# Expert stage of a two-layer perceiver: blocks of 32 tokens in four column strips

**Profiler page.** How to read it: one execution, slowest core, us unless ns; L and a number is a source line. 1 busy time by engine, 2 the same in 40 slices (tenths; PEclk the granted TensorE clock), 3 DMA queues, 4 the chain that set the end, 5 groups by cost and what they waited for, 6 DMA issues and landing times.

```text
span 2038.0 us, 29893 instructions
## 1 busy us (share of the span) xinstructions
PE 1919.6 (94%) x12286; PEld 1402.8 (69%) x12286; DVE 886.5 (43%) x1994; ACT 803.9 (39%) x1280; POOL 89.7 (4%) x46
## 2 busy tenths in 40 slices
PE   6899999999999889898999999999999987999998
PEld 3576777777777647546768767767766486777776
DVE  6556456456465466530172063054155573121211
ACT  2234534534533615322284374275265351111111
POOL 0000000000000020002100200100200000000000
PEclk9999999999999989998999999999999997999999
DMA  3121121111112240010101100100120003876763
GB/s 141 41 83 47 42 83 47 43 61 69 42 42 73 84 166 1 1 62 21 42 2 43 42 1 24 61 1 22 42 104 24 2 1 130 285 265 240 270 235 125
DMA packets 79795, 158.39 MB, mean 78 GB/s; under 512 B 4928, under 2 KB 5056, under 8 KB 79680
## 3 DMA queue, kind: packets, MB, share of 16 engines
q1 hardware_dynamic: 79680, 156.76, 21.8%
HBM read 154.65 MB, written 2.10 MB: 77 GB/s over the span
## 4 chain that ended last, share of the span: by engine, by line
PE 81%; ACT 10%; DVE 6%; DVEq 1%; issue 1%; DMA 1%; POOL 0%; SPq 0%; ACTq 0%
PE ps L1383 15%; PE ps L1873 6%; PE ps L1758 4%; PE ps L1709 3%; PE ps L1710 3%; PE ps L1711 3%; PE ps L1527 3%; PE ps L1736 3%; PE ps L1499 3%; PE ps L1443 3%; ACT SM L790 3%; PE ps L1475 3%; PE ps L1445 3%; PE ps L1444 3%; PE ps L1737 3%; PE ps L1738 3%
## 5 line engine op out<-in xcount | busy, mean ns | idle before, releaser
L1240 DVE TENSOR_SCALAR_CACHE_REDUCE SM<-ps 128x512 f32<-128x512 f32 x256 | 164.7, 686 | 250.1 <-PE ps L1749 250.1
L1758 PEld LDWEIGHTS ps<-ident,SM 128*128 128x128 f32 x1024 | 110.4, 140 | 56.8 <-issue 30.9
L1383 PEld LDWEIGHTS ps<-xeT,w1r 128*128 128x128 f32 x1152 | 135.4, 195 | 11.7 <-issue 11.7
L1758 PE MATMUL ps<-ident,SM 128*128 128x128 f32 x1024 | 131.7, 278 | 10.3 <-ACT SM L797 9.0
L1383 PE MATMUL ps<-xeT,w1r 128*128 128x128 f32 x1152 | 137.8, 279 | 0.8 <-ACT xeT L844 0.8
L790 ACT ACTIVATE SM<-SM,nb 128x2048 f32<-128x2048 f32 x64 | 128.4, 2012 | 0.0
L1873 PE MATMUL ps<-w2r,hT 128*128 128x512 f32 x288 | 128.1, 592 | 0.0
L797 ACT ACTIVATE SM<-ps 128x512 f32<-128x512 f32 x176 | 94.5, 601 | 47.3 <-PE ps L1758 47.0
L850 ACT ACTIVATE hT<-ps,b1T 128x128 f32<-128x128 f32 x144 | 41.2, 368 | 180.0 <-PE ps L1383 180.0
L959 DVE SCALAR_TENSOR_TENSOR z<-ps,xrs,cK 128x512 f32<-128x512 f32 x64 | 48.0, 750 | 141.7 <-PE ps L1445 141.7
L997 DVE CUSTOM_DVE_ANT_0 SM<-ps,mbias 128x512 f32<-128x512 f32 x128 | 83.5, 687 | 36.7 <-PE ps L1499 35.2
(11 more groups left out here) (331 smaller groups left out, 4060.1 us busy)
## 6 DMA issues: line engine op xcount, KB each, us to landing
w1r<-in_L_ffn_w SPq DMA_DIRECT2D x36, 1024.0 KB, 5.2
w2r<-in_L_ffn_w SPq DMA_DIRECT2D x36, 1024.0 KB, 7.4
rowx<-in_ctx SPq DMA_DIRECT2D x16, 1024.0 KB, 7.5
xTa<-ctx_t SPq DMA_DIRECT2D x8, 1024.0 KB, 5.1
xT_o<-ctx_t SPq DMA_DIRECT2D x8, 1024.0 KB, 5.1
xT<-ctx_t SPq DMA_DIRECT2D x8, 1024.0 KB, 5.1
xT_odd<-ctx_t SPq DMA_DIRECT2D x8, 1024.0 KB, 5.2
Wqkv<-in_L_attn_W_qkv SPq DMA_DIRECT2D x1, 3072.0 KB, 13.7
```

Of the source, the lines that this page charges most:

```text
L1240: dve.tensor_scalar(SM1[:, X1.half(b, g), h, c * X1.CHUNK:(c + 1) * X1.CHUNK], bank(h), 1.0, None, ALU.mult, ALU.max, accum_out=pm[:, h, c ...
L1383: i = pe.matmul(dst, lhs(k), rhs(k), start=(k == 0), stop=(k == KT - 1))
L1758: m = pe.transpose(ps[:, turning(b, n), j * P:(j + 1) * P], SM1[:, X1.half(b, g), h, (4 * q + j) * P:(4 * q + j + 1) * P], ident[:, :])
```

**Starting point.**

| what | value |
|---|---|
| median of 3 runs | 2036.51 us (2034.66 to 2037.81) |
| time of the profiled execution | 2040.15 us |
| its span | 2038.0 us |
| PE busy | 1919.6 us (94%) |
| DVE busy | 886.5 us (43%) |
| ACT busy | 803.9 us (39%) |
| read from HBM | 154.65 MB |
| mean granted clock of PE | 0.974 |

**Task.**

```python
B, S, H, E, DFF = (4, 2048, 512, 8, 2048)   # x itself is (4, 128, 512): 512 tokens
x = hidden_states.reshape(-1, h)
gate_probs = softmax(x @ gate_w.T)
expert_idx = argmax(gate_probs)             # one expert for each token
expert_w = gate_probs[expert_idx]
for e in range(8):
    ye = relu(x @ w1[e] + b1[e]) @ w2[e] + b2[e]     # w1[e] 512 x 2048, w2[e] 2048 x 512
    out = out + where(expert_idx == e, ye * expert_w, 0)
```

**Change tried.** Slots of an expert now begin at a multiple of 32, and a block has 32 tokens (at most 23 blocks). In a block the tokens are the stationary operand and the weights the moving one: the 128 columns of the array are four strips of 32, and four products, one for each strip, write to four groups of 32 partitions of one bank. In the up step strip j holds a quarter of the hidden features; in the down step strip j sums a quarter of the hidden features' contributions, and the four partial sums are added in the mixing product, whose DT has the block's slots four times. All tokens are gathered once, ahead of the loop, into 768 columns. The mixing products accumulate in banks 0 to 3 over the whole loop, and DVE adds them to x at the end. There are eight loops, one for each expert, and each expert's weights are loaded once into one of two buffers, those of experts 0 and 1 without a wait for the routing table. b1 is added by DVE from rows, ReLU is ACT's after the transposition.

```diff
-CH = F // 512
 FT = F // P
-TMAX = T // P + E - 1
+TB = 32
+CT4 = P // TB
+TMAX = T // TB + E - 1
+SL = (TMAX + 1) * TB
+SA = 256
 
...
+        xeT = sb("xeT", [P, SL // TB, KT, TB], f32, moe)
+        xe = sb("xe", [P, KT, TB], f32, moe)
+        hup = sb("hup", [P, D], f32, moe)
+        hT = sb("hT", [P, D], f32, moe)
         ysb = sb("ysb", [P, D], f32, moe)
         yh = sb("yh", [P, D], f32r, moe)
         yl = sb("yl", [P, D], f32r, moe)
-        b2r = sb("b2r", [P, D], f32, moe)
...
+        ring = ExitStack()
+        sb("ring_pad", [P, 10 * D * KT // 2], f32, ring)
+        w1_first = sb("w1_first", [P, KT, F], f32, ring)
+        w2_first = sb("w2_first", [P, FT // 2, D], f32, ring)
+        w1_second = sb("w1_second", [P, KT, F], f32, ring)
+        w2_second = sb("w2_second", [P, FT, D], f32, ring)
+        w2_q2 = sb("w2_q2", [P, CT4, D], f32, ring)
+        ring.close()
+        route = ExitStack()
+        sb("route_pad", [P, 30 * D * KT // 2], f32, route)
+        zmh = sb("zmh", [P, B, D], f32r, route)
+        zml = sb("zml", [P, B, D], f32r, route)
+        Dm = sb("Dm", [P, B, SL], f32r, route)
+        slots = sb("slots", [P, SL], f32, route)
+        route.close()
+        w1b = (w1_first, w1_second)
+        w2b = ((w2_first[:, 0:CT4, :], w2_first[:, CT4:, :], w2_q2[:, :, :], w2_q3[:, :, :]),
+               tuple(w2_second[:, q * CT4:(q + 1) * CT4, :] for q in range(KT)))
+        b1r, b2r = QT[:, 0:2, :], QT[:, 2:4, :]
...
-            sp.wait_ge(es["ring_free"], 1)
-            sp.wait_ge(es["table"], 1)
-            blocks = sp.value_load(tab[0:1, TMAX:TMAX + 1], min_val=1, max_val=TMAX)
+
             w1 = a["L1_ffn_w1"].rearrange("e (k p) f -> e p k f", p=P)
             w2 = a["L1_ffn_w2"].rearrange("e (f p) n -> e p f n", p=P)
-            with sp.Fori(0, blocks) as t:
-                e = sp.value_load(tab[0:1, bass.ds(t, 1)], min_val=0, max_val=E - 1)
-                for c in range(CH):
-                    sp.wait_ge(es["ring_free"], t * CH + c + 1)
-                    sp.dma_start(w1r[:, c], w1[e, :, :, c * 512:(c + 1) * 512]).then_inc(es[f"w1_in{c}"], 16)
-                    sp.dma_start(w2r[:, c], w2[e, :, c * KT:(c + 1) * KT, :]).then_inc(es[f"w2_in{c}"], 16)
-                sp.wait_ge(es["y_out"], t + 1)
-                sp.dma_start(b2r[:, :], a["L1_ffn_b2"][e, :].rearrange("(o n) -> o n", o=1).partition_broadcast(P)).then_inc(es["b2_in"], 16)
-            sp.wait_ge(es["x_moe"], blocks * B)
-            sp.dma_start(out.rearrange("b n d -> n b d"), x[:, :, :]).then_inc(outs, 16)
-            sp.wait_ge(outs, 16)
+
+            def up_weights(e):
+                for half in (0, 1):
+                    ks = slice(half * KT // 2, (half + 1) * KT // 2)
+                    sp.dma_start(w1b[e % 2][:, ks, :], w1[e, :, ks, :]).then_inc(es[f"w1_in{e % 2}{half}"], 16)
+
+            def down_weights(e):
+                for q in range(KT):
+                    sp.dma_start(w2b[e % 2][q], w2[e, :, q * CT4:(q + 1) * CT4, :]).then_inc(es[f"w2_in{e % 2}{q // 2}"], 16)
+
+            def biases(e):
+                for j in range(CT4):
+                    sp.dma_start(b1r[j * TB:(j + 1) * TB, e % 2, :], a["b1_rows"][e, j].rearrange("(o n) -> o n", o=1).partition_broadcast(TB)).then_inc(es[f"b_in{e % 2}"], 16)
+                sp.dma_start(b2r[0:TB, e % 2, :], a["L1_ffn_b2"][e, :].rearrange("(o n) -> o n", o=1).partition_broadcast(TB)).then_inc(es[f"b_in{e % 2}"], 16)
+            up_weights(0)
+            down_weights(0)
+            sp.wait_ge(ms["y_pe"], 2 * per["y_pe"])
+            up_weights(1)
+            sp.wait_ge(es["b_free"], 1)
+            biases(0)
+            biases(1)
+            sp.wait_ge(es["gather"], 2 + KT)
+            down_weights(1)
+            sp.wait_ge(es["table"], 1)
+            for e in range(2, E):
+                end = sp.value_load(tab[0:1, e - 2:e - 1], min_val=1, max_val=TMAX)
+                sp.wait_ge(es["up"], end)
+                up_weights(e)
+                sp.wait_ge(es["down"], end)
+                down_weights(e)
+                sp.wait_ge(es["y_out"], end)
+                biases(e)
+            for b in range(B):
+                sp.wait_ge(es["x_moe"], b + 1)
+                sp.dma_start(out[b], x[:, b, :]).then_inc(outs, 16)
+            sp.wait_ge(outs, B * 16)
...
+            pool.wait_ge(ms["y_pe"], 2 * per["y_pe"])
+            pool.memset(b2r, 0.0).then_inc(es["b_free"], 1)
+            pool.iota(slots[:, :], [[1, SL]], base=0, channel_multiplier=0, allow_small_or_imprecise_dtypes=True).then_inc(es["c"], 1)
+            pool.memset(yh[:, :].bitcast(f32), 0.0).then_inc(es["yh"], 1)
+            pool.memset(yl[:, :].bitcast(f32), 0.0).then_inc(es["yl"], 1)
+            pool.memset(DT[:, :].bitcast(f32), 0.0).then_inc(es["dt"], 1)
...
+            def high_rows(b):
+                act.wait_ge(ln["z"], 4 * B + b + 1)
+                act.activation(zmh[:, b, :], z[:, b, :], ACT.Copy).then_inc(es["zh"], 1)
+            layer_norm(4, 4, lambda b: high_rows(b - 1) if b else None)
+            high_rows(B - 1)
             act.wait_ge(es["ex_in"], 1)
             act.activation(ex[:, :, :], ex[:, :, :], ACT.Exp).then_inc(es["ex_out"], 1)
+            act.wait_ge(es["gather"], 1)
+            for n in (0, 1):
+                act.activation(xeT[:, 0:SA // TB, 2 * n:2 * n + 2, :], bank(n).rearrange("p (k s i) -> p s k i", k=2, i=TB), ACT.Copy).then_inc(es["xg"], 1)
+            act.wait_ge(es["xg"], 2)
+
+            def next_rows(t):
+
+                act.activation(xe[:, :, :].rearrange("p k i -> p (k i)"), xeT[:, :, :, :].rearrange("p s k i -> p (s k i)")[:, bass.ds(t * P, P)], ACT.Copy).then_inc(es["xe"], 1)
+            next_rows(0)
+            for k in (0, 1):
+                act.wait_ge(es["gather"], 2 + k)
+                act.activation(xeT[:, SA // TB:, k, :], bank(4 + k).rearrange("p (s i) -> p s i", i=TB), ACT.Copy).then_inc(es["xg"], 1)
+            act.wait_ge(es["xg"], 4)
+            act.wait_ge(es["xg_d"], 3)
             act.wait_ge(es["table"], 1)
-            blocks = act.value_load(tab[0:1, TMAX:TMAX + 1], min_val=1, max_val=TMAX)
-            act.wait_ge(es["gather"], 1)
-            act.activation(xeT[:, :, :], bank(0).rearrange("p (k n) -> p k n", k=KT), ACT.Copy).then_inc(es["xe"], 1)
-            with act.Fori(0, blocks) as t:
-                e = act.value_load(tab[0:1, bass.ds(t, 1)], min_val=0, max_val=E - 1)
-                for c in range(CH):
-                    act.wait_ge(es["up"], t * CH + c + 1)
-                    for f in range(KT):
-                        act.activation(hT[:, c % 2, f, :], ps[:, 2 + c % 2, f * P:(f + 1) * P], ACT.Relu,
-                                       bias=b1T[:, bass.ds(e * FT + (c * KT + f), 1)]).then_inc(es["h"], 1)
-                act.wait_ge(es["y_out"], t + 2)
-                act.activation(yh[:, :], ysb[:, :], ACT.Copy).then_inc(es["yh"], 1)
-                act.wait_ge(es["gather"], t + 2)
-                act.activation(xeT[:, :, :], bank(0).rearrange("p (k n) -> p k n", k=KT), ACT.Copy).then_inc(es["xe"], 1)
+            start, end = 0, act.value_load(tab[0:1, 0:1], min_val=1, max_val=TMAX)
+            for e in range(E):
+                after = act.value_load(tab[0:1, e + 1:e + 2], min_val=1, max_val=TMAX) if e + 1 < E else None
+                with act.Fori(start, end) as t:
+                    act.wait_ge(es["up"], t + 1)
+                    next_rows(t + 1)
+                    act.wait_ge(es["tr"], t + 1)
+                    act.activation(hT[:, :], bank(5), ACT.Relu).then_inc(es["h"], 1)
+                    act.wait_ge(es["y_out"], t + 1)
+                    act.activation(yh[:, :], ysb[:, :], ACT.Copy).then_inc(es["yh"], 1)
+                start, end = end, after
...
+            dve.tensor_tensor(over_limit[:, :, :], limit[:, :, :], count.unsqueeze(2).to_broadcast([P, E, T // TB]), ALU.is_lt)
+            dve.drain()
+            dve.tensor_reduce(nblk[:, :], over_limit[:, :, :], AX.X, ALU.add)
+            dve.drain()
+            dve.scalar_tensor_tensor(sums[:, :, :], nblk[:, :].unsqueeze(1).to_broadcast([P, 2 * E, E]), 1.0, tri[:, :, :], ALU.max, ALU.mult)
+            dve.drain()
+            dve.tensor_reduce(ends[:, :], sums[:, :, :], AX.X, ALU.add)
+            dve.drain()
+            dve.tensor_tensor(cand[:, :, :], rank, over(ends[:, E:2 * E]), ALU.add)
+            dve.tensor_copy(tab[:, :], ends[:, 0:E]).then_inc(es["table"], 1)
+            dve.drain()
+            dve.tensor_tensor(cand[:, :, :], cand[:, :, :], oh[:, 0:B, :].bitcast(f32), ALU.mult)
+            dve.drain()
+            dve.tensor_reduce(pos[:, :], cand[:, :, :], AX.X, ALU.add)
+            dve.drain()
+            for cols in (slice(0, SA), slice(SA, SL)):
+                for b in range(B):
+                    i = dve.tensor_scalar(Dm[:, b, cols], slots[:, cols], pos[:, b:b + 1], None, ALU.is_equal)
+                i.then_inc(es["dm"], 1)
```

(258 more changed lines are left out.)

24 lines of the change are left out of this document (8 added, 16 removed).

**Effect.** The kernel now needs 4.1% less time.

| what | before | after |
|---|---|---|
| median | 2037.03 us (2034.66 to 2037.81) | 1953.3 us (1949.04 to 1957.45) |
| ratio | 1 | 0.9591, interval 0.9568 to 0.9613 |
| span of the profiled execution | 2038.0 us | 1951.2 us |
| PE busy | 1919.6 us | 1819.4 us |
| read from HBM | 154.65 MB | 146.46 MB |

The account below looks back on a forecast made before the run. TensorE was taken to bound the expert stage. The terms 1698 + 10 + 15 + 2 + 212 + 10 + 7 summed to 1954 us, 20 lower with less clock loss or better overlap; 1945 us was given, about 2080 us if strips were held back.

Parts of the forecast that it names:

- The overlap of the strips: Expert stage: up and down products in column strips take 4.0 us each per block, after attention strips' factor of about 3.5.
- The strongest way to the other side: Expert stage: each float32 product's two passes hold back the next strip; block about 17 us, time about 2080; no chance given.
- A block: Expert loop: up 4.0, down 4.0, mixing 1.8, transposes 0.5, waits 0.3, together 10.6 us; about 20 blocks, 212 us.
- the 0.3 us for waits: Expert loop: allowance of 0.3 us for waits within each block's 10.6 us.
- The stalls: Expert loop: an expert's weights take 21.5 us, two blocks, so TensorE waits at experts with one block; 10 us added.
- Ahead of the loop: Before the expert loop: routing chain shrinks from 16 to about 10 us; one wide gather takes about 15 against 7.
- The sum: Whole kernel: 1698 + 10 + 15 + 2 + 212 + 10 + 7 = 1954 us, 20 lower with less clock loss or better overlap.
- behind the loop: After the expert loop: the tail stays near 7 us.

**Why the prediction was right, and which terms were off.**

**The main cause.** The expert stage is bound by TensorE before, and after it too but for two stalls, and its products cost the same for a slot: 28.1 us for 128 slots (0.220 us) with full-width products, 3.43 + 3.57 = 7.0 us for 32 slots (0.219 us) in four strips. What falls is the number of slots. Rounding each expert's tokens up to 128 gave 9 blocks or 1152 slots for 512 tokens; rounding up to 32 gives 21 blocks or 672. That takes the products from 253 to 147 us, 106 us. The gather that was repeated for every block, 32 us, leaves the loop. Given back are 24 us of mixing, since each small block is mixed over all 512 tokens, 5 us of transposes and about 25 us of stalls. The stretch from the first up product to the mixing of the first 128 tokens in the last block shrinks from 308.7 to 226.5 us; with 3.2 us ahead of it and 1.4 us behind it that is the whole 86.8 us of the spans (2038.0 to 1951.2). How the gain divides between padding and gather is read from the two traces; no run changed one of them alone.

**The overlap of the strips: right, and underrated.** The forecast of 4.0 us for the up step and as much for the down step rested on attention products in strips that had shown a factor of about 3.5. Measured were 3.43 and 3.57 us. With all products put into one strip a step took 13.73 us and the kernel 2362.44 us: the factor is 4.00, and without it the kernel with the smaller blocks is 323 us slower than the 2039.81 us of before, measured beside it. The Trainium skill, "TensorEngine Tiling (Array Packing)", section "When to Use Tiling", names this step for a streaming operand of 32 columns: swap it with the stationary one and use four column tiles. The same page's section "Theoretical Speedup" gives up to four times for such a dimension, and this case measured 4.00.

**The strongest way to the other side did not come.** It was that the two instructions of each float32 product hold back the next strip, for about 2080 us. It was read from 16 instructions of the kernel's start that took 3.6 us, only 1.9 times faster than one after another at full clock. Their mean duration of 1057 ns is that of the products that ran behind a stall here, at a granted clock of 0.50 (1062 ns, against 592 ns at full clock). Counted at that pace, 16 instructions one after another would be 13.8 us, and 3.6 us is again a factor of 3.8. So the row was no evidence against overlap. That those first products ran at 1.2 GHz is inferred from their duration. The granted clock of their stretch reads 1.00, but the trace of before has no record of the clock that early: the first one comes about 20 us into the span, and the products ran at 14.6 to 17.2 us.

**A block: 9.5 us instead of 10.6.** The steps were overrated by 1.0 us together; mixing took 2.06 us instead of 1.8, and the 0.3 us for waits did not come as idle time of PE: only the weight loads of the down step waited for ACT's eviction, 6.9 us over 19 blocks. 21 blocks came instead of 20: 199.5 us instead of 212.

**The stalls: the mis-sized term, 25 us instead of 10.** The forecast added 10 us for TensorE waiting on weights behind experts with one block. The place was right: behind experts with one block (6 and 20 tokens; the eight have 67, 33, 6, 92, 20, 151, 101 and 42). An expert's 8 MB need 21.5 us at 390 GB/s, a block gives 9.5 us. What the forecast left out: the buffers hold two experts, so no load can run while both are full and the first is still in use (0.07 of the DMA engines busy at 1730 to 1740 us), and then the weights of two experts must follow one another from 1741.4 us on, 16.8 MB, the last of which landed at 1790.0 us and the biases behind them at 1791.3 us. Without the reloads the kernel took 1928.5 us, 24.8 us less, with blocks unchanged at 9.50 us. Two empty blocks put into the stalls left the time at 1953.85 us. With the biases loaded ahead of w2 it was 1947.96 us, with the last w2 landing at 1791.3 us: of the 25 us some 5 lay in the order of the queue, though the intervals of that run and of the change overlap, and the rest in the loads. Of the 25 us, about 4.3 are not waiting: after each stall the transposes, four mixing products and a down step took 7.15 and 7.08 instead of 4.94 us. PE had stood idle from 1781.3 to 1792.2 us in the first stall, the granted clock fell meanwhile (0.53 from 1786 to 1791 us), and PE took up its work at 0.50, the lower of the two levels, 1.2 GHz (length, PE busy, granted clock, DMA share, GB/s):

```profile
1791.00:1796.00 5.00, 3.80 (x16) 0.50 1.01 419
```

From 1796 to 1800 us it reads 0.93, and behind the second stall 0.50 from 1839 to 1844 us.

**Ahead of the loop: 6 us sooner than the sum.** The first gather product started at 1703.8 us instead of the forecast 1708 and the 1714.14 us of before; gather and mixing start-up took 14.9 us instead of 17. The chain no longer waits for ACT's copy of the high part (1.81 us before), and DVE's steps from the token counts to the first Dm take 3.5 us (1700.18 to 1703.68) instead of 7.6 us; no run changed one of these alone.

**The sum.** 1945 us was forecast and 1953.3 us measured; the forecast's own terms added up to 1954 us, or 20 us less with better overlap. In the trace, errors of about +14 us in the stalls stand against -12 us in the blocks and -6 us ahead of them, with +2 us behind the loop (9 instead of 7), and the measured time is 2 us more than the span. So that the sum of 1954 us came so near is luck in part: its errors cancelled.

**What to carry to other kernels.**

When every group is rounded up to a block, first compare the cost per slot, a slot being a place for a token, at both block sizes: if strips keep it equal, the saving is the padding, and what each block costs regardless of its size (here 2.5 us of mixing and transposes) is what grows. With two weight buffers, look at the smallest group: its successor's weights can't be loaded until the buffer before it is free, and an idle DMA just ahead of a stall shows that. Small transfers that an early step needs may be better placed ahead of large ones in the same queue: here that gave 5 us, which the intervals do not separate from nothing.

**What the runs showed of the hardware.**

Products of float32 in four column strips overlap fully: 32 instructions of 512 columns in 3.43 us, against 13.73 us in one strip. The order matters only beyond a depth: two products (four instructions) of one strip in a row left the time at 1953.31 us, four products (eight instructions) in a row made a step about 8.6 us and the kernel 2116.69 us. This fits a strip that holds four instructions while TensorE goes on to the next strip; the depth is inferred from these two orders, and three products in a row were not tried. Instructions of different strips also start in another order than the program's: one for the next strip began at 1769.82 us, one that stood ahead of it at 1770.24 us. The Trainium skill, "TensorE: Matmul & The Clock Gate", section "The mechanism" of the part on row and column tiling, says that matmuls keep program order in start and end. With eight instructions of a strip in a row the starts in this trace differ from that, 1769.82 against 1770.24 us, and the measurement decides; the ends are modelled in these profiles and show nothing on it.

SyncE's own issue of a transfer can be held up: one 1 MB load of w2 took 6.99 us to issue (1767.41 us), where the same kind of issue just ahead of it took 0.51 us, and everything behind it in SyncE's program waited as long. Ahead of it were the 4 MB of w1, issued at 1760.39 us, and two loads of 1 MB each, with the DMA engines busy throughout (share 1.03 from 1763 to 1776 us). That a limit on outstanding transfers holds it up is inferred; no run varied it.
